# A gated cross-attention and BitLinear layer: batch 6 transposed by DMA, and all orders dealt anew

## What was changed

Only batch 7 is left in `PE_BATCHES`. Batch 6's tokens and products go by the copies and the DMA transpose: `hq_whole(6, 0)` and `(6, 2)` on ScalarE, `(6, 1)` and `(6, 3)` on GpSimd, which rounds all the products of batches 6 and 7 as before. The orders of all five programs and the whole table of banks are written anew.

```diff
-PE_BATCHES = (6, 7)
+PE_BATCHES = (7,)
+POOL_ROUNDED = (6, 7)
 BANK = {
-    ("ewT", 0): (5,), ("embT", 0): (2, 6, 2, 1, 7, 3, 1, 1), ("embT", 1): (3, 0, 4, 0, 1, 2, 6, 3),
+    ("ewT", 0): (1,), ("embT", 0): (7, 4, 3, 1, 6, 4, 5, 4), ("embT", 1): (6, 3, 5, 0, 4, 3, 3, 3),
...
         def rounded_of(b, t):
-            if b in PE_BATCHES:
-                return hr_pool, 2 * dma_batch(b) + NT * PE_BATCHES.index(b) + t + 1
-            return (hr_act if t % 2 else hr_pool), 2 * dma_batch(b) + t // 2 + 1
+            if b in POOL_ROUNDED:
+                return hr_pool, 2 * POOL_ROUNDED[0] + NT * POOL_ROUNDED.index(b) + t + 1
+            return (hr_act if t % 2 else hr_pool), 2 * b + t // 2 + 1
...
# SP: DMAs
             fetch_x(0, 0)
-            fetch_ctx(0, 0)
             fetch_x(0, 1)
             fetch_positions(0)
+            fetch_ctx(0, 0)
             fetch_ctx(0, 1)
+            fetch_wk()
             fetch_wv()
-            fetch_wk()
...
+            xq_rows(6, 0)
             store(5, 1)
+            xq_rows(6, 1)
+            hq_rows(6, 0)
+            hq_rows(6, 1)
+            hq_rows(6, 3)
+            hq_rows(6, 2)
             store(6, 0)
             store(6, 1)
...
# GpSimd
             quantise(6, 1)
+            hq_whole(6, 1)
             rsqrt(7, 3, 1)
             quantise(6, 2)
             quantise(6, 3)
+            hq_whole(6, 3)
             quantise(7, 0)
...
# ScalarE
-            gates_and_bias()
             normalise(0, 0, 0)
             normalise(0, 0, 1)
+            gates_and_bias()
+            exp_positions(0)
             wkv_upper(0)
             wkv_upper(1)
...
             silu(6, 2)
-            hq_columns(6, 0)
+            hq_whole(6, 0)
             token_quantise(7, 0)
-            product_scales(7, 0)
             silu(6, 3)
             xq_columns(7, 0)
-            hq_columns(6, 1)
+            product_scales(7, 0)
+            silu(7, 0)
             normalise(7, 3, 1)
-            silu(7, 0)
-            hq_columns(6, 2)
+            hq_whole(6, 2)
             token_quantise(7, 1)
             silu(7, 1)
             xq_columns(7, 1)
-            hq_columns(6, 3)
             product_scales(7, 1)
...
# TensorE
             gate(6, 3)
-            hq_rows(6, 0)
+            xq_rows(7, 0)
             up(6, 3)
+            gate(7, 0)
             down(6, 0)
-            xq_rows(7, 0)
-            hq_rows(6, 1)
-            gate(7, 0)
+            gate(7, 1)
             up(7, 0)
-            gate(7, 1)
-            hq_rows(6, 2)
             up(7, 1)
             down(6, 1)
-            down(6, 2)
             xq_rows(7, 1)
-            hq_rows(6, 3)
             gate(7, 2)
             up(7, 2)
             hq_rows(7, 0)
             gate(7, 3)
             up(7, 3)
             hq_rows(7, 1)
+            down(6, 2)
             down(6, 3)
             down(7, 0)
+            down(7, 1)
             hq_rows(7, 2)
-            down(7, 1)
             hq_rows(7, 3)
             down(7, 2)
             down(7, 3)
```

More of the change, by code:

```diff
@@ L70 @@
+    ("down", 2): (6, 3, 7, 0, 2, 4, 5, 5), ("down", 3): (2, 0, 0, 5, 0, 3, 4, 1), ("g", 0): (0, 0, 0, 0, 0, 0, 0, 2),
[3 rows of a table added]
+    ("xqP", 1): (0, 0, 0, 0, 0, 0, 1, 6), ("hqP", 1): (0, 0, 0, 0, 0, 0, 0, 1), ("hqP", 2): (0, 0, 0, 0, 0, 0, 0, 5),
     ("hqP", 3): (0, 0, 0, 0, 0, 0, 0, 0),
@@ L1244, in _ @@
             n1_upper(2, 0)
-            n1_upper(2, 1)
+            exp_keys(3, 0, 0)
+            exp_keys(3, 0, 1)
+            half_sigmoid(3, 0)
+            exp_keys(3, 1, 0)
+            exp_keys(3, 1, 1)
+            exp_keys(3, 2, 0)
+            hq_whole(0, 2)
+            exp_keys(3, 2, 1)
+            exp_keys(3, 3, 0)
+            exp_keys(3, 3, 1)
+            half_sigmoid(3, 1)
+            n1_upper(2, 1)
+            e_upper(3, 0)
+            normalise(1, 2, 0)
+            tile_sums(3)
+            e_upper(3, 1)
+            e_upper(3, 2)
+            e_upper(3, 3)
             quantise(0, 3)
-            normalise(1, 3, 0)
             hidden_upper(2, 0)
+            hidden_upper(2, 1)
             hidden_whole(2, 0)
-            hidden_upper(2, 1)
             hidden_upper(2, 2)
@@ new lines, in _ @@
+            scale_floor(0, 0)
+            scale_inverse(0, 0)
+            scale_factor(0, 0)
+            tile_stats(2, 1, 1)
+            first_residual(2, 1)
+            tile_stats(2, 1, 2)
+            mean_variance(2, 1, 0)
+            tile_stats(2, 1, 3)
+            product(0, 1)
+            product_max(0, 1)
+            second_residual(1, 0)
+            mean_variance(2, 1, 1)
+            emb_lower(3, 0)
+            second_residual(1, 1)
+            emb_lower(3, 1)
+            scale_floor(0, 1)
@@ L2149, in _ @@
             hidden_lower(2, 2)
-            divided(3, 0)
+            hidden_lower(2, 3)
+            token_max(1, 0)
             scale_out(0, 3)
             token_scales(1, 0)
-            output(0, 2)
             output(0, 3)
+            sum_lower(3)
+            gated(3, 0)
+            tile_stats(1, 3, 2)
+            inverse(3, 0)
+            divided(3, 0)
+            gated(3, 1)
+            tile_stats(1, 3, 3)
             inverse(3, 1)
-            hidden_lower(2, 3)
+            mean_variance(1, 3, 1)
@@ L2186, in _ @@
-            neg_max(4, 0)
+            hidden_lower(2, 5)
+            hidden_lower(2, 6)
+            first_residual(3, 0)
+            hidden_lower(2, 7)
+            token_scales(1, 1)
+            scale_out(1, 0)
+            tile_stats(3, 1, 0)
+            product(1, 1)
+            first_residual(3, 1)
+            emb_lower(4, 0)
+            product_max(1, 1)
+            tile_stats(5, 0, 0)
+            emb_lower(4, 1)
+            tile_stats(3, 1, 1)
+            scale_floor(1, 1)
+            second_residual(2, 0)
@@ L2187, in _ @@
+            tile_stats(3, 1, 2)
             mean_variance(3, 1, 0)
-            tile_stats(3, 1, 2)
-            scale_out(1, 0)
+            second_residual(2, 1)
             scale_inverse(1, 1)
             scale_factor(1, 1)
-            second_residual(2, 0)
+            key_max(4, 0)
             tile_stats(3, 1, 3)
+            mean_variance(3, 1, 1)
+            tile_stats(5, 0, 1)
+            neg_max(4, 0)
+            product(1, 2)
+            tile_stats(5, 0, 2)
+            key_max(4, 1)
@@ L2249, in _ @@
             output(1, 3)
-            inverse(4, 0)
-            divided(4, 0)
-            hidden_lower(3, 3)
-            hidden_lower(3, 4)
-            inverse(4, 1)
+            token_max(2, 0)
+            token_scales(2, 0)
             tile_stats(2, 3, 2)
             tile_stats(2, 3, 3)
-            hidden_lower(3, 5)
+            mean_variance(2, 3, 1)
+            gated(4, 0)
+            gated(4, 1)
+            inverse(4, 0)
+            inverse(4, 1)
+            token_max(2, 1)
+            divided(4, 0)
@@ L2319, in _ @@
             e_lower(5, 2)
+            scale_factor(2, 2)
+            e_lower(5, 3)
+            product_max(2, 3)
             scale_floor(2, 3)
@@ L2387, in _ @@
-            scale_factor(3, 1)
-            tile_stats(4, 2, 2)
-            product(3, 2)
-            weighted(6, 0, 0)
-            scale_out(3, 0)
-            weighted(6, 0, 1)
+            product_max(3, 0)
+            scale_floor(3, 0)
+            scale_out(3, 0)
+            scale_inverse(3, 0)
+            first_residual(5, 0)
+            product(3, 1)
+            scale_factor(3, 0)
+            product_max(3, 1)
+            key_max(6, 0)
+            key_max(6, 1)
+            neg_max(6, 0)
@@ new lines, in _ @@
+            tile_stats(7, 0, 0)
+            neg_max(6, 1)
+            tile_stats(5, 1, 0)
+            tile_stats(7, 0, 1)
+            mean_variance(7, 0, 0)
+            tile_stats(5, 1, 1)
+            weighted(6, 0, 0)
+            weighted(6, 0, 1)
+            weighted(6, 1, 0)
+            scale_floor(3, 1)
+            weighted(6, 1, 1)
+            scale_inverse(3, 1)
+            scale_factor(3, 1)
+            product(3, 2)
+            weighted(6, 2, 0)
+            weighted(6, 2, 1)
@@ L2393, in _ @@
+            weighted(6, 3, 0)
+            weighted(6, 3, 1)
+            tile_stats(4, 2, 0)
             first_residual(5, 1)
             tile_stats(5, 1, 2)
-            weighted(6, 1, 0)
-            weighted(6, 1, 1)
+            e_lower(6, 0)
+            tile_stats(5, 1, 3)
+            e_lower(6, 1)
+            tile_stats(4, 2, 1)
+            mean_variance(4, 2, 0)
+            e_lower(6, 2)
+            e_lower(6, 3)
             product_max(3, 2)
+            mean_variance(5, 1, 0)
@@ L2458, in _ @@
             product_max(4, 0)
+            token_max(4, 1)
+            scale_floor(4, 0)
+            token_scales(4, 1)
+            first_residual(6, 0)
+            scale_inverse(4, 0)
+            scale_factor(4, 0)
+            tile_stats(6, 1, 0)
+            tile_stats(6, 1, 1)
+            mean_variance(6, 1, 0)
             hidden_lower(5, 7)
```

(229 more changed lines are left out.)

1644 lines of the change are left out of this document (737 added, 907 removed), and 20 rows, old and new, of the table BANK.

## The program it belongs to

```python
# cross-attention layer, a local AFT, on normalised x and a context
emb = _layernorm(x) + ctx
q, k, v = emb @ wq + bq, emb @ wk + bk, emb @ wv + bv
w = pos_bias * (abs(i - j) < 64)
ek, ew = exp(k - max_k), exp(w - max_w)
y = sigmoid(q) * (ew @ (ek * v)) / (ew @ ek)
a = _layer_norm(y @ wo + bo + emb, gamma, beta)
n = _layer_norm(relu(a @ w1 + b1) @ w2 + b2 + a, gamma, beta)
x = x + tanh(g_xattn[0]) * n
# feed-forward with quantised activations (8 bit) and weights (-1, 0, 1)
t = _layernorm(x)
gate, up = silu(bitlinear(t, w_gate)), bitlinear(t, w_up)      # 256 -> 1024
x = x + tanh(g_ffn[0]) * bitlinear(gate * up, w_down)           # 1024 -> 256
# bitlinear(x, w): scale = 127 / max|x| over a token; round(x * scale) / scale, times the quantised w
```

## The kernel as it stood

| | us |
|---|---|
| median of three runs | 475.49 |
| the profiled execution | 474.36 |
| its span | 472.3 |
| TensorE matmul busy | 456.7 (97%) |
| VectorE busy | 418.8 (89%) |
| ScalarE busy | 367.6 (78%) |
| GpSimd busy | 267.4 (57%) |
| TensorE weight load busy | 385.2 (82%) |

### Profiler output for the unedited kernel

The page is one execution under the profiler, slowest core; times in us unless marked ns, Lnnn a source line. Parts: engine busy times, 40 slices in busy tenths (PEclk is TensorE's granted clock), DMA queues, the critical chain, the costliest instruction groups (busy, mean ns, idle before and its releaser), DMA issues. The chain is left out here.

```text
span 472.3 us, 10276 instructions
## 1 busy us (share of the span) xinstructions
PE 456.7 (97%) x3096; PEld 385.2 (82%) x3096; DVE 418.8 (89%) x1061; ACT 367.6 (78%) x700; POOL 267.4 (57%) x409
## 2 busy tenths in 40 slices
PE   8899999999999999999999999999999999999795
PEld 8688979888779887789878888788887889799453
DVE  7899997999899888978999889999898998977995
ACT  2755789998856887897669877787786868988974
POOL 7234693595127574373934875465945557469842
PEclk9999999999999999999999999999999999999999
DMA  6571260304440223202144430251511130332001
GB/s 208 147 249 44 92 223 22 68 3 78 101 111 12 59 62 112 53 23 57 34 112 70 68 119 6 46 99 26 124 23 36 26 111 12 52 76 67 0 24 67
DMA packets 64005, 34.48 MB, mean 73 GB/s; under 512 B 41937, under 2 KB 63441, under 8 KB 63953
## 3 DMA queue, kind: packets, MB, share of 16 engines
q1 hardware_dynamic: 62848, 33.83, 28.7%
q10 hardware_dynamic: 1104, 0.00, 0.1%
HBM read 20.20 MB, written 4.19 MB: 52 GB/s over the span
## 5 line engine op out<-in xcount | busy, mean ns | idle before, releaser
L2740 PE MATMUL ps<-w_hi,h_hi 128*128 128x256 f32 x256 | 73.7, 288 | 0.0
L2740 PE MATMUL ps<-w_lo,h_hi 128*128 128x256 f32 x256 | 71.3, 278 | 0.0
L2740 PE MATMUL ps<-w_hi,h_lo 128*128 128x256 f32 x256 | 71.2, 278 | 0.0
L996 ACT ACTIVATE h_hi<-ps,cols 128x512 fp32r<-128x512 f32 (+1 forms) x72 | 45.6, 641 | 16.8 <-PE ps L2740 14.4
L2740 PE MATMUL ps<-n1T_hi,w_hi 128*128 128x512 f32 (+1 forms) x144 | 55.9, 388 | 1.2 <-DVE n1T_lo L1775 0.7
L1746 DVE RECIPROCAL ps<-ps 128x512 f32<-128x512 f32 x16 | 53.5, 3352 | 0.0
L2740 PE MATMUL ps<-n1T_hi,w_lo 128*128 128x512 f32 (+1 forms) x144 | 52.9, 367 | 0.0
L2740 PE MATMUL ps<-n1T_lo,w_hi 128*128 128x512 f32 (+1 forms) x144 | 52.8, 367 | 0.0
L572 POOL TENSOR_TENSOR mv<-mv,cols 128x2 f32<-128x2 f32 x64 | 13.5, 211 | 67.7 <-DVE mv L1699 67.5
L1781 DVE TENSOR_TENSOR h_lo<-ps,h_hi 128x512 fp32r<-128x512 f32 (+1 forms) x72 | 43.2, 622 | 8.6 <-ACT ps L1001 8.5
L2740 PEld LDWEIGHTS ps<-w_hi,h_hi 128*128 128x128 f32 x256 | 48.2, 188 | 1.7 <-issue 0.2
(11 more groups left out here) (194 smaller groups left out, 1453.2 us busy)
## 6 DMA issues: line engine op xcount, KB each, us to landing
x_in<-in_x_dram SPq DMA_DIRECT2D x16, 256.0 KB, 3.0
emb<-in_ctx_dram SPq DMA_DIRECT2D x16, 256.0 KB, 3.2
work<-in_x_dram SPq DMA_DIRECT2D x8, 512.0 KB, 4.0
out_dram<-work SPq DMA_DIRECT2D x16, 256.0 KB, 2.3
work<-in_L_xattn_w_dram SPq DMA_DIRECT2D x2, 1024.0 KB, 7.6
work<-in_L_ffn_w_gate_dram SPq DMA_DIRECT2D x1, 1024.0 KB, 5.7
work<-in_L_ffn_w_up_dram SPq DMA_DIRECT2D x1, 1024.0 KB, 5.6
place_c<-in_L_ffn_w_down_dram SPq DMA_DIRECT2D x1, 1024.0 KB, 7.6
```

Source lines behind the costliest of these rows:

```text
L996: nc.scalar.activation(h_hi[:, m % RING, c], h_bank(b, m, p)[:, c], ACT.Relu, bias=b1_col[:, m:m + 1]).then_inc(h_hi_ok.sem, 1)
L2740: last = nc.tensor.matmul(dst, lhsT, rhs, start=(i == 0 and not begun), stop=(i == n - 1 and ends))
```

## Expected

It took TensorE to bound the kernel until about 437 us and VectorE behind that; 475.5 - 0.3 (token transposes) - 1.0 (start) + 0.5 (late down products) gave 474.7, shaded to 474.5 us, range 471.3 to 477.8.

## On the chip

Run time went up by 0.76%.

The changed kernel took 478.97 us (median of 20 runs), the kernel before 475.32 us (20 runs): 3.65 us more, a ratio of 1.0076 with a 95% interval of 1.0059 to 1.0093. The prediction had 474.5 us and a range up to 477.8.

The account below looks back on a forecast made before the run.

Parts of the forecast that it names:

- The start gives back about 1 us: In the first 50 us, new orders put the first normalisation ahead of the small loads' users, giving back about 1 us idle.
- The token transposes among the last matmuls of the bound part: 0.3 us: Before about 437 us, where TensorE bounds: batch 6's token transposes leave the last matmuls, a gain of 0.3 us.
- four small groups: Batch 6's small groups for the tokens, counted among the work the change removes, besides product transposes and column copies.
- Removing transposes and column copies gains 2 to 3 us on TensorE and 2 us on ScalarE, and neither sets the pace: Last stretch, behind about 437 us: TensorE gains 2 to 3 us, ScalarE about 2 us, but VectorE bounds there.
- The late down products of batch 6 behind two DMA transposes: 0.5 us: Late, down(6,2) and down(6,3) wait for two DMA transposes, and batch 7's copies into the same buffers wait for these: 0.5 us added.
- The way to 478.5 us by DMA transposes one behind the other: Strongest slower way: batch 6's third and fourth DMA transposes take 6.2 us in sequence, batch 7's copies start about 4 us late.
- the sum itself, 475.5 - 0.3 - 1.0 + 0.5: Whole kernel: 475.5 less token transposes 0.3 and start 1.0, plus late down products 0.5, gives 474.7 us, shaded to 474.5.
- a faster time needs the new orders to close idle time: Whole kernel: faster by over 0.5% needs new orders that also close idle time elsewhere; chance of that outcome 0.29.

## Review

### Why the prediction was wrong

It forecast 474.5 us, no change, with a range of 471.3 to 477.8; the kernel took 478.97 us against 475.32 us, a ratio of 1.0076 (1.0059 to 1.0093). **The main cause is the new orders and banks of all five programs, not the move of batch 6's transposes to DMA.** With the move alone undone and the new orders kept, the kernel took 479.70 us, no less than the changed one. In the traces the new orders cost 1.7 us in the body, up to the last fp32r matmul (which ended at 439.3 and not 437.6 us), and 2.1 us in the end behind it (36.8 and not 34.7 us). Of the latter, 1.2 us come from a fall of TensorE's clock to half for 3.4 us: two kernels with the same new end in which it did not come took 35.6 us there.

Point by point:

- **The start gives back about 1 us.** Right in size: the first key product (the first matmul of batch 0's attention) began at 15.03 us and not at 15.94. Which of the moved calls brought it was not tried.
- **The token transposes among the last matmuls of the bound part: 0.3 us.** Right as far as one trace tells: with them back, the last fp32r matmul ended at 439.7 us and not at 439.3. The "four small groups" for the tokens were two on TensorE; ScalarE's two token copies were replaced by two others.
- **Removing transposes and column copies gains 2 to 3 us on TensorE and 2 us on ScalarE, and neither sets the pace.** The sizes were right: 32 transposes of products and four column copies of 1.11 us went, two ScalarE copies of 1.14 us and two GpSimd copies of 1.05 us came. That they do not set the pace was right too. What it left out is that an engine off the path may still lose its clock. In the 20 us behind the last fp32r matmul TensorE was busy for 13.2 us, against 17.0 us before; then the granted clock was 0.50 for 3.4 us, eight transposes took 1.06 us and not 0.61, and VectorE stood 1.14 us waiting for them. With 98 transposes that compute nothing put into the gaps the fall in the end was gone and the end took 35.6 us. But the missing transposes of batch 6 were not what brought it: with them back in TensorE's program the clock still fell in the end (half for 3.4 us from 444.9 us in its profile), right behind waits of 1.25 and 0.66 us between the products.
- **The late down products of batch 6 behind two DMA transposes: 0.5 us.** Too much. From the last product pass to the end it was 10.9 us, against 10.8 before; the last of batch 6's DMA transposes was issued at 458.5 us and landed 3.1 us later, and the down products that need it began at 464.8 us, with no wait for a DMA.
- **The way to 478.5 us by DMA transposes one behind the other.** The number came near the outcome by luck. The third and fourth DMA transposes were indeed issued 1.3 us apart, but they overlapped and landed after 3.2 and 3.1 us, at 460.4 and 461.7 us, and not 6.2 us after the first issue. Batch 7's first copy did start 4.7 us later than before (465.9 and not 461.2 us), behind batch 6's down products, which wait in TensorE's order and not for the DMA, and the stretch from the last product pass to the end did not grow by it.
- **The step that failed** is the sum itself, 475.5 - 0.3 - 1.0 + 0.5. It priced the move and the start and had no term for the re-dealt body, as if TensorE's small idle time there (3.1 us in 422) would stay as it was, and none for the re-dealt end or its clock. The idle time went to 5.1 us, with one wait of 1.6 us for a VectorE result and one of 1.1 us for a DMA transpose, and the busy time grew by 0.6 us; the end grew by 0.9 us without the fall and by 2.1 us with it. The prediction said that a faster time needs the new orders to close idle time; it did not turn that round. In a body that is 99% full, new orders had 3.1 us to win, and the prediction set no bound on what they could lose.

How firm this is. That the move does not cost the time is shown by the kernel that undid it inside the new orders (at the same mean clocks its runs took 0.2 to 0.3 us more than the changed kernel's); the move inside the old orders was not run, and new orders and new banks were never changed apart. That the end's orders cost about 2 us is shown by a kernel with the old body and the new end: 478.72 us against 475.25 us, of which 1.7 us were a wait at the seam, where the old orders hand over to the new, and an end of 36.8 us. That 1.2 us of this are the fall is shown by the lengths of the end: 36.7 to 36.8 us in the three profiles that have it at that place, 35.6 us in the two that have the same calls and not the fall. What makes it come or not is open: one of these two had the added transposes, and the other, with none, was as idle in its end as the changed kernel. That the body costs 1.7 us is read from the traces and fits the kernel with the new body and the old end (479.1 us at full clock, 2.6 us of it waits at the seam), but no run without a seam shows it alone. At full clock the two kernels stand 3.5 us apart (478.0 and 474.6 us), and body (1.7 us) and end without the fall (0.9 us) explain 2.6 us of it; 0.9 us is not placed. The runs of the changed kernel at full clock span 1.6 us. Why the body's orders are worse can't be put down to two calls either: with the two largest waits taken out of their places the kernel took 479.85 us, and waits of 0.5 to 0.7 us stood elsewhere.

### What to carry to other kernels

When a diff moves one thing and re-deals the order of everything, price the re-deal too: an engine that is 99% busy for 400 us has 3 us to win by it and may lose more, and the named change may be the part that doesn't matter. Undoing the named change inside the new order is the run that tells. An engine whose clock can fall has a cost that is not in its busy time: look at how long it will stand idle ahead of a place where another engine waits for it, and read the mean clock of every run before comparing medians. Where two versions are crossed at a seam, look for a wait at the seam in the trace before reading the time.

### What the runs showed of the hardware

- TensorE's granted clock took two levels only in every stretch looked at, 1.00 and 0.50 (2.4 and 1.2 GHz). Behind 20 us in which it was busy for 5.70 and 7.54 us in ten it fell for 3.4 us; with f16 transposes of the identity filling the gaps (9.39 and 8.69 us in ten) it did not. In a kernel with the old body and the same end it was busy for 7.50 us in the second ten and did not fall either, so the idle time goes with the fall and does not always bring it. The Trainium skill, "TensorE: Matmul & The Clock Gate", section "HAM oscillation — how this bites in real kernels", says that waits for DMA between bursts of matmuls bring the clock down. The trace agrees in part: here the waits are for ScalarE and VectorE and the longest is 1.42 us, where that section has 3 to 5 us, and in one kernel the same waits brought no fall.
- The same page of the Trainium skill, section "Part 4: PE-mode transpose", says that a transpose doesn't count as activity of TensorE in the same way as a matmul. Here 98 added transposes and nothing else went with a clock of 1.00 through the stretch where it had fallen, and none of six runs has the mean of 0.996 that 11 of 20 had without them; the measurement decides.
- A second fall of the clock, from 33 to 37 us into the span and for 10.2 to 13.7 us, stood in the profiles of four of the six experiments. In the kernel with the filled end TensorE was busy for 19.5 of the 20.3 us ahead of it, so idle time alone does not account for it. Two runs of the kernel before (480.1 and 481.6 us beside a median of 475.25) have the low mean clock that such a fall would give; they were not profiled. What brings it was not tried.
- Two DMA transposes of 128x1024 bf16 that were issued 1.3 us apart landed after 3.2 and 5.3 us, and TensorE waited 1.1 us for the second. Two others, issued 1.3 us apart at 457.2 and 458.5 us, landed after 3.2 and 3.1 us; what held up the one is not shown. The changed kernel, issues from 415 to 426 us:

```profile
L379 SPq DMA_TRANSPOSE w_bit<-place_c x2: 1232/1247/1262, 417.2 to 418.6; - x2
...
DMA to landing us min/median/max: 3.2/4.3/5.3
```
